# Splitting the down-projection of a mixture of experts into three rounded products, two chunks behind the up-projection

**Trace summary.** One profiled execution on the slowest core, in us unless ns is written; L12 is line 12 of the kernel. 1 busy time (PEld: TensorE's weight loads), 2 busy tenths in 40 slices (PEclk: granted clock), 3 DMA queues, 4 the chain that ended last, 5 costly groups with the idle time before them and its releaser, 6 DMA issues.

```text
span 606.5 us, 6310 instructions
## 1 busy us (share of the span) xinstructions
PE 495.2 (82%) x2060; PEld 341.3 (56%) x2060; DVE 406.2 (67%) x939; ACT 230.8 (38%) x449; POOL 199.7 (33%) x133
## 2 busy tenths in 40 slices
PE   4867678789888999899898995885686678999894
PEld 3545455557666666555564662564554446677572
DVE  3989988977775454362555338787988976743454
ACT  3341554435534343364342432443442345302102
POOL 3215633353432325224242224552143334400001
PEclk9986999979997999899997998997987979899998
DMA  8900000000000000000003000000000000000000
GB/s 324 400 4 0 1 1 1 0 1 1 2 0 1 0 2 0 0 1 18 1 1 138 1 0 1 1 0 2 1 1 0 0 1 1 1 0 1 0 2 35
DMA packets 3055, 14.27 MB, mean 24 GB/s; under 512 B 720, under 2 KB 1104, under 8 KB 2640
## 3 DMA queue, kind: packets, MB, share of 16 engines
q1 hardware_dynamic: 2016, 12.97, 5.4%
q10 hardware_dynamic: 1008, 0.91, 0.5%
HBM read 13.35 MB, written 0.52 MB: 23 GB/s over the span
## 4 chain that ended last, share of the span: by engine, by line
PE 53%; DVE 27%; ACT 10%; issue 6%; POOL 2%; DMA 1%; POOLq 0%; SPq 0%; DVEq 0%; ACTq 0%
PE TB L1362 9%; PE SC L1236 7%; PE MB L1265 5%; DVE mx L954 4%; PE SC L1337 4%; PE SC L1336 4%; PE SC L1335 4%; DVE probs L960 4%; ACT probs L691 3%; PE TB L1252 3%; PE SC L1399 2%; PE SC L1401 2%; PE SC L1400 2%; ACT PT L702 2%; DVE PT L1100 2%
## 5 line engine op out<-in xcount | busy, mean ns | idle before, releaser
L572 POOL TENSOR_TENSOR probs<-probs,rden 128x1232 f32<-128x1232 f32 x32 | 72.3, 2258 | 163.1 <-DVE rden L974 163.1
L1100 DVE SCALAR_TENSOR_TENSOR PT<-SC,col,PT 128x512 f32<-128x512 f32 x64 | 48.0, 749 | 80.7 <-ACT PT L748 61.6
L1236 PE MATMUL SC<-Kp,xnT 128*128 128x385 f32 (+1 forms) x192 | 92.8, 595 | 6.3 <-ACT xnT L685 2.9
L1252 PE MATMUL TB<-sqw,probs 128*128 128x128 f32 x320 | 50.6, 293 | 47.5 <-ACT PT L702 34.8
L691 ACT ACTIVATE probs<-probs 128x770 f32<-128x770 f32 x64 | 42.2, 710 | 99.7 <-DVE probs L960 99.7
L1362 PE MATMUL TB<-PT,w 128*128 128x512 f32 x128 | 69.0, 621 | 10.6 <-DVE PT L1100 10.6
L1265 PE MATMUL MB<-PT,Vp 128*128 128x256 f32 (+1 forms) x320 | 74.8, 391 | 0.0
L1335 PE MATMUL SC<-x_part,w_hi 128*128 128x512 f32 x128 | 73.8, 576 | 0.0
L1252 PEld LDWEIGHTS TB<-sqw,probs 128*128 128x128 f32 x320 | 37.2, 145 | 64.1 <-ACT PT L702 42.4
L748 ACT ACTIVATE PT<-SC,col 128x512 f32<-128x512 f32 x64 | 43.9, 687 | 74.8 <-PE SC L1337 74.8
L1265 PEld LDWEIGHTS MB<-PT,Vp 128*128 128x128 f32 (+1 forms) x320 | 63.4, 199 | 14.4 <-issue 6.0
(11 more groups left out here) (186 smaller groups left out, 768.1 us busy)
## 6 DMA issues: line engine op xcount, KB each, us to landing
w<-w_in SPq DMA_DIRECT2D x1, 4096.0 KB, 15.1
kv<-kv_in SPq DMA_DIRECT2D x4, 512.0 KB, 8.1
w<-w_in SPq DMA_DIRECT2D x1, 2048.0 KB, 19.6
kv<-w_in SPq DMA_DIRECT2D x1, 2048.0 KB, 7.6
sqw<-sqw_in SPq DMA_DIRECT2D x1, 808.0 KB, 12.4
x<-x_in SPq DMA_DIRECT2D x1, 512.0 KB, 3.8
out<-x SPq DMA_DIRECT2D x2, 256.0 KB, 2.0
row<-row_in ACTq DMA_DIRECT2D x1, 378.5 KB, 6.8
```

Source lines behind the costliest of these rows:

```text
L572: pool.tensor_tensor(pv, pv, rden[:, k % 3, :].rearrange("p (h a) -> p h a", a=1) .broadcast_to([P, H, SK]), ALU.mult).then_inc(probs_read ...
L1100: dve.scalar_tensor_tensor(out=gg[:, j % 2, :], in0=SC[2 * (j % 2)][:, :], scalar=col[:, bass.ds(e * 2 * FT + (COL["b1"][0] + j), 1)], in1 ...
L1236: ins = pe.matmul(dst, q, Kp[l % 2][:, u * B // U, SK * h0:SK * h1], start=True, stop=not masked)
L1252: ins = pe.transpose(TB[n % 2][0:m, P * (c - c0):P * (c - c0) + P], probs[:, k % 3, k0:k0 + m], ident)
```

**Starting point.**

- median of 3 runs: 608.83 us
- the profiled execution, its span: 606.5 us
- TensorE busy: 495.2 us (82%)
- VectorE busy: 406.2 us (67%)
- ScalarE busy: 230.8 us (38%)
- GpSimd busy: 199.7 us (33%)

**Task.**

```python
h12 = x @ W1[e] + b1[e]              # 128 -> 1024, as two halves
g   = h12[..., :512] * gelu(h12[..., 512:])
y   = g @ W2[e] + b2[e]              # 512 -> 128: the down-projection
out += share[e] * y                  # share is 0 for experts not chosen
```

**Patch.** The down-projection becomes three fp32r products as well: high weight by high gate, high weight by low gate, low weight by high gate. ScalarE copies the gates and the down-weights to fp32r (`gate_high`, `down_high`), VectorE subtracts for the low part of the gates (`gate_low`), GpSimd for that of the weights (`down_low`). The down-projection of a chunk is issued two chunks behind its up-projection. VectorE's loop over experts is written out, with the weighing of the expert before in the third chunk (j == 2) of the next expert, behind that chunk's gate and the subtraction.

```diff
--- before.py
+++ after.py
@@ -216,11 +216,12 @@
         o.extend(rest.pop(0))
 
     u = U - 1
+    o.append(("w2split",))
     weave([("moe1", 0, e, e + 1) for e in range(E)],
           [[], [("xt", 3, u - 1), ("backT", 1, u), ("back", 1, u)] + stats(3, u), apply(3, u) + [("convk",)], [("r1", 1)], [("r1b", 1)],
            [("r2", 1), ("r3", 1)], [("xsplit", 1), ("r3x", 1)], [("r3b", 1)]])
     o.append(("r4", 1))
-    weave([("moe1", 1, 0, 1), ("moe1", 1, 1, 2), ("moe1", 1, 2, 3), ("moe1", 1, 3, 4), ("moe1", 1, 4, 8)],
+    weave([("moe1", 1, e, e + 1) for e in range(E)],
           [[], [("back1", 0)] + stats(4, 0) + [("back1", 1)] + stats(4, 1), apply(4, 0) + apply(4, 1), [("conv3a",)], [("conv3b",), ("kvT", 3)]])
     rest = attentions([2, 3], {(0, "a"): [("back1", 2)] + stats(4, 2) + [("back1", 3)] + stats(4, 3),
                                (0, "b"): [("ln_apply", 4, 2)],
@@ -373,6 +374,9 @@
         hT = scr[0:64, 1, :]
         w3 = kv[:, 0:E * F1].rearrange("p (e f) -> p e f", e=E)
         wo3 = sb("wo3", [P, FT, P])
+        g_hi = sb("g_hi", [P, 2, SQ], F32R)
+        g_lo = sb("g_lo", [P, 2, SQ], F32R)
+        w2_hi1 = sb("w2_hi1", [P, F1], F32R)
 
 
         with ExitStack() as attention:
@@ -385,7 +389,9 @@
         w_hi = sb("w_hi", [P, 2, 2 * F1], F32R)
         sb("gap_v", [P, B * HK - 4 * F1])
         w_lo = sb("w_lo", [P, 2, 2 * F1], F32R)
-        sb("gap_k", [P, B * HK - 4 * F1 + HK])
+        w2_lo = sb("w2_lo", [P, 2, F1], F32R)
+        w2_hi0 = sb("w2_hi0", [P, F1], F32R)
+        sb("gap_k", [P, B * HK - 4 * F1 + HK - 3 * F1])
         x_part = sb("x_part", [P, B, HK], F32R)
         x_hi = [x_part[:, b, 0:SQ] for b in range(B)]
         x_lo = [x_part[:, b, SQ:2 * SQ] for b in range(B)]
@@ -410,6 +416,10 @@
         ld_w3 = sem("ld_w3")
         w_high = sem("w_high")
         w_split = sem("w_split")
+        w2_high = sem("w2_high")
+        w2_split = sem("w2_split")
+        gh_ready = sem("gh_ready")
+        gl_ready = sem("gl_ready")
         x_split = sem("x_split")
         w3_high = sem("w3_high")
         w3_split = sem("w3_split")
@@ -556,6 +566,14 @@
                 pool.tensor_tensor(w_lo[:, m % 2], w1[:, m % E, :], w_hi[:, m % 2].bitcast(F32),
                                    ALU.subtract).then_inc(w_split, 1)
 
+            def down_low(m):
+
+                pool.wait_ge(w2_high, m + 1)
+                if m >= 2:
+                    pool.wait_ge(y_step, FT * (m - 1))
+                pool.tensor_tensor(w2_lo[:, m % 2, :], w2[:, m % E].rearrange("p f n -> p (f n)"),
+                                   (w2_hi0, w2_hi1)[m % 2][:, :].bitcast(F32), ALU.subtract).then_inc(w2_split, 1)
+
             for item in ORDER:
                 kind = item[0]
                 if kind in ("ln_stats", "r1", "norm3"):
@@ -603,6 +621,7 @@
                     for e in range(e0, e1):
                         if E * b + e + 1 < B * E:
                             low_part(E * b + e + 1)
+                            down_low(E * b + e + 1)
                         add(e, e % 2, e == 0)
                 elif kind == "w3split":
                     at = slice(item[1] * E // 4, (item[1] + 1) * E // 4)
@@ -613,6 +632,8 @@
 
                     pool.wait_ge(scores_full, 3 * nth("S", 1, U - 1, UT - 1))
                     low_part(0)
+                elif kind == "w2split":
+                    down_low(0)
 
         @block.scalar
         def _(act):
@@ -630,6 +651,20 @@
             def high_part(m):
 
                 act.activation(w_hi[:, m % 2], w1[:, m % E, :], ACT.Copy).then_inc(w_high, 1)
+
+            def down_high(m):
+
+                if m >= 2:
+                    act.wait_ge(y_step, FT * (m - 1))
+                act.activation((w2_hi0, w2_hi1)[m % 2][:, :], w2[:, m % E].rearrange("p f n -> p (f n)"),
+                               ACT.Copy).then_inc(w2_high, 1)
+
+            def gate_high(n):
+
+                act.wait_ge(g_ready, n + 1)
+                if n >= 2:
+                    act.wait_ge(y_step, n - 1)
+                act.activation(g_hi[:, n % 2, :], gg[:, n % 2, :], ACT.Copy).then_inc(gh_ready, 1)
 
             for item in ORDER:
                 kind = item[0]
@@ -753,8 +788,14 @@
 
                                     act.wait_ge(ytmp_ready, m - 1)
                                 act.activation(pbc[:, m % 2, :], ps[:, :], ACT.Copy).then_inc(evac_act, 1)
-                            elif j == 1 and m + 1 < B * E:
+                            if n > FT * E * b:
+                                gate_high(n - 1)
+                            if j == 1 and m + 1 < B * E:
                                 high_part(m + 1)
+                            if j == 2 and m + 1 < B * E:
+                                down_high(m + 1)
+                            if e == E - 1 and j == FT - 1:
+                                gate_high(n)
                 elif kind == "mrow":
                     _, l, b = item
 
@@ -775,6 +816,10 @@
 
                     filled(act, ("vp", 2, B - 1, 2))
                     high_part(0)
+                elif kind == "w2split":
+                    act.wait_ge(pt_full, 3 * nth("T", 1, U - 1, UT - 1))
+                    act.wait_ge(scores_full, 3 * nth("S", 1, U - 1, UT - 1))
+                    down_high(0)
                 elif kind == "moe3" and item[3] == E:
                     b = item[1]
                     for f in range(FT):
@@ -1079,40 +1124,41 @@
                 elif kind == "moe1":
                     _, b, e0, e1 = item
 
-                    def weigh(e, par, copied):
-
-                        dve.wait_ge(y_step, FT * e + (FT * E * b + FT))
-                        dve.wait_ge(evac_act, copied)
-
-                        if not (b == 0 and e0 < 3 and e1 < E):
-                            dve.wait_ge(acc_done, e + (E * b - 1))
-                        dve.scalar_tensor_tensor(out=ytmp[:, par, :], in0=TB[par][:, :],
-                                                 scalar=col[:, bass.ds(e + COL["b2"][0], 1)], in1=pbc[:, par, :],
-                                                 op0=ALU.add, op1=ALU.mult).then_inc(ytmp_ready, 1)
-
-                    def expert(e, par, before):
-
-
+                    def weigh(e):
+
+                        m = E * b + e
+                        dve.wait_ge(y_step, FT * (m + 1))
+                        emptied(dve, ("bc1", b, e))
+                        if m >= 2:
+                            dve.wait_ge(acc_done, m - 1)
+                        dve.scalar_tensor_tensor(out=ytmp[:, m % 2, :], in0=TB[m % 2][:, :], scalar=colv("b2", e),
+                                                 in1=pbc[:, m % 2, :], op0=ALU.add,
+                                                 op1=ALU.mult).then_inc(ytmp_ready, 1)
+
+                    def gate_low(n):
+
+                        dve.wait_ge(gh_ready, n + 1)
+                        if n >= 2:
+                            dve.wait_ge(y_step, n - 1)
+                        dve.tensor_tensor(g_lo[:, n % 2, :], gg[:, n % 2, :], g_hi[:, n % 2, :].bitcast(F32),
+                                          ALU.subtract).then_inc(gl_ready, 1)
+
+                    for e in range(e0, e1):
                         for j in range(FT):
-                            dve.wait_ge(gelu_ready, FT * e + (FT * E * b + j + 1))
-                            if not (b == 0 and e0 == 0 and j < 2):
-                                dve.wait_ge(y_step, FT * e + (FT * E * b + j - 1))
-                            dve.scalar_tensor_tensor(out=gg[:, j % 2, :], in0=SC[2 * (j % 2)][:, :],
-                                                     scalar=col[:, bass.ds(e * 2 * FT + (COL["b1"][0] + j), 1)],
-                                                     in1=gel[:, j % 2, :], op0=ALU.add,
-                                                     op1=ALU.mult).then_inc(g_ready, 1)
-                            if j == 0 and before is not None:
-                                weigh(e - 1, 1 - par, before)
-
-                    if e1 - e0 > 1:
-                        taken = USE["bc1", b, e0][2] - e0
-                        with dve.Fori(e0, e1, 2) as e:
-                            expert(e, 0, e + (taken - 1))
-                            expert(e + 1, 1, e + taken)
-                    else:
-                        expert(e0, e0 % 2, USE["bc1", b, e0 - 1][2] if e0 else None)
+                            n = FT * (E * b + e) + j
+                            dve.wait_ge(gelu_ready, n + 1)
+                            if n >= 2:
+                                dve.wait_ge(gl_ready, n - 1)
+                            dve.scalar_tensor_tensor(out=gg[:, n % 2, :], in0=SC[2 * (n % 2)][:, :],
+                                                     scalar=colv("b1", 2 * FT * e + j), in1=gel[:, n % 2, :],
+                                                     op0=ALU.add, op1=ALU.mult).then_inc(g_ready, 1)
+                            if n > FT * E * b:
```

(39 more changed lines are left out.)

**Forecast.** TensorE sets the pace before the change; afterwards GpSimd's order was expected to stall it between experts. Stalls of 57 us, less 20 of vanished waits, plus 9 for the clock give +46: 655 us, range 632 to 678.

**Effect.** New time over old: 1.1187, so slower.

The changed kernel takes 682.37 us (median of three runs, 680.41 to 682.70) against 608.83 before: 1.1187 times as long, with a 95% interval of 1.1145 to 1.1229. It is 73.5 us slower.

What follows compares the result with a forecast made beforehand.

Steps and rivals of the forecast that it cites:

- The main cause: GpSimd at expert boundaries: the low part of the up-weights follows a later add; an expert takes about 13.6 instead of 9.21 us.
- the splits would cost about 1 us per expert: Before the late add: about 1 us for the longer split behind an expert's first chunk.
- 20 us of old waits would vanish: Layer 1's experts: of 26 us of waits for interleaved work, 20 us vanish in the new stalls.
- by 11 us in the prediction: TensorE, 64 chunks: three rounded products (0.69 us) replace the f32 down-projection (0.86), gaining 0.17 a chunk, 11 us in all.
- the gate's row, 0.75: VectorE's subtraction and weighing in the chain between experts: each at most a gate's 0.75 us.
- 57 us of stalls: Boundaries between experts: 4.4 us more at 13 of them, not behind a batch's first expert nor the last; 57 us.
- 9 for the clock: TensorE behind the stalls of nearly 4 us each: a lower granted clock for some microseconds, about 9 us more.
- 13.6 us: One expert's time: about 7.0 us in series with hand-overs, 5.6 of projections before, about 1 for the longer split.
- the 26 us: Layer 1's experts before the change: 173 us against 147 for 16 experts at 9.21; the 26 us are waits for interleaved work.

**Why the prediction had the direction and the cause, and too small a size.**

The prediction was 655 us with a range of 632 to 678; the kernel took 682.4, 73.5 more than before. The main cause is the one that it named, a low part of the weights that comes too late for TensorE: 37.5 us went away when that alone was put right. But that is half of the loss. The step that failed is the other one, that the splits would cost about 1 us per expert and that 20 us of old waits would vanish: the splits cost about 38 us where nothing hid them, and in this kernel 24.3 us of new waits took the place of 10.6 us of old ones.

**The main cause: GpSimd's order, with the weighing moved late.** The prediction said that the weighing in the third chunk makes the add late, that the low part of the up-weights stands behind the add in GpSimd's program, and that TensorE waits for it at the expert boundaries. The trace shows this step by step: in an expert without interleaved work the ScalarE copy that the low part needs was done at 411.14, and the low part started at 415.65, right behind the add of 414.43; TensorE was idle for 3.65 us in front of an expert's up-projection. The Trainium skill, "PSUM — Partial Sum Buffer", section "Engine vs sequencer instructions", calls GpSimd's queue strictly first in, first out; the trace agrees, with those 4.5 us. With the low part put ahead of the add, and nothing else, the time fell from 682.4 to 644.9 us. The kernel before, with only the weighing moved to the third chunk, took 661.7 us, beside 611.0 without that move. Both ways show that this order matters, by 37 to 51 us. The likely reason that the two figures differ is that in the changed kernel waits of the split hide behind the same idle time: TensorE waited 14.6 us for low gates in it, and 28.6 once the low part came in time.

**The splits, hardly counted.** The prediction allowed about 1 us per expert for the longer way through the split, inside the wait for the low part, and put nothing for the other chunks. That step failed. With the order mended the kernel was still 5.5% slower than before, and with the splits taken out as well it took 607.1 us, the time before. So the splits cost about 38 us net where nothing else hides them, though TensorE's own work got cheaper, by 11 us in the prediction: three products 0.23 us apart, 0.69 us, instead of 0.86 us in f32. Two parts of these 38 can be told apart:

- About 16 us: GpSimd's subtractions hold up VectorE, above all its subtraction for the low gates. That one reads two operands from SBUF; it took 0.68 us alone and up to 2.85 us when it started while GpSimd was at its low part, and then ended about 0.55 us behind GpSimd. With GpSimd's subtractions cut to 16 columns, part of the computation left out, the time went from 644.9 to 629.1 us and TensorE's wait for low gates from 28.6 to 17.8. Of the 15.1 us that VectorE's busy time in the stage lost, about 9 are the subtraction's and about 6 those of other operations. The gate itself, with one operand in PSUM, took 0.75 us before and after, GpSimd at work or not. The prediction priced the subtraction by the gate's row, 0.75, and so priced its work and not its waits.
- About 22 us, from 629.1 to 607.1: in the main the longer way itself. GELU, gate, ScalarE's copy and VectorE's subtraction come one after the other, each behind the same engine's work for the next chunk, and TensorE still waited 17.8 us for low gates in that kernel; a quiet expert took 9.58 us instead of 9.21. That difference is 6 us for 16 experts, an estimate; the two profiled executions lie 27 us apart, 19 of them in the stage, 6 behind it and 2 ahead. So most of it lies in experts with interleaved work of other stages, which shares VectorE, and outside the stage; how it divides was not tried, nor was a distance of three chunks.

**The sum, term by term.** It was 57 us of stalls (4.4 us at 13 boundaries between experts), 20 off for waits that vanish in them, and 9 for the clock: +46. The two profiled spans differ by 74. An expert was put at 13.6 us, and at 14.3 with its share of the clock (9 us over 13 boundaries); it measures 14.77, where a quiet expert took 9.21 before, because the low part took 2.79 us where it met VectorE's subtraction, not 2.38, and because the up-projection behind each idle time ran at the lower clock, its six products in 2.7 us instead of 1.39. At 13 boundaries that would make 13 x (14.77 - 9.21) = 72 us instead of 66. The stage grew by 65, so of the waits for interleaved work about 7 us net vanished and not 20: the term that was off most. It took all of the 26 us by which the stage was longer than 16 quiet experts for waits; but TensorE was idle for only 12.3 us of that stage, 10.6 of them waiting for gates, so no more than that could vanish. Those waits went, and in the changed kernel it waited 14.6 us for low gates and 9.7 for normalised tokens from VectorE; 33.9 us were for the low part, at 10 boundaries. And 9 us, 3.5 ahead of the stage and 5.5 behind it, had no term at all; part of the first is that the kernel's first key projection started at 10.0 us instead of 7.7, before any work that changed, and about 2 of the second are normalisations that GpSimd held up. No experiment looked for the cause of the rest; with nothing split the stage began as late, at 194.8 us, and the time behind it was that of before, 242.2 and 242.3 us. These three make 6 + 13 + 9 = 28 us, which is what was missing.

**The clock.** The prediction expected a lower clock behind each stall of about 4 us. It came behind most: after 3.65 us of idle time the granted clock was 0.50 and products followed 0.43 us apart for about 3 us, then 0.23; after one stall of 3.15 us it stayed at 1.00. The Trainium skill, "TensorE: Matmul & The Clock Gate", section "Wait — 56ns, not 53.3ns?", gives 426.7 ns from start to start for 512 columns at 1.2 GHz, and 215.7 at 2.4; the trace agrees on the first with 0.43 us and is a little slower on the second with 0.23. TensorE's busy time in the stage rose from 160.6 to 176.2 us, although its products take less time at full clock.

**What to carry to other kernels.**

When a consumer is moved later in one engine's program, look at what stands behind its own consumer in the next engine's queue: here a weighing two chunks later pushed an add, and the add pushed a weight preparation that had been ready to start 4.5 us earlier. A cheaper product on the engine that sets the pace is paid for by the engines that prepare its operands; count their steps as a way from end to end against the distance that hides it, and not as busy shares, which only went from 67% to 71% for VectorE and stayed at 33% for GpSimd here. Before giving VectorE and GpSimd subtractions of two SBUF operands in the same stretch, take the time of one that overlaps the other from a trace.

**What the runs showed of the hardware.**

A VectorE subtraction of two 128x512 f32 operands in SBUF, 0.68 us alone, took 2.79 us when it started 0.12 us behind a GpSimd subtraction of 2.36 us, and 1.71 us when it started in the middle of one; the other way round, a GpSimd subtraction that began during VectorE's took 2.79 us instead of 2.34. They do not share the time; one waits for the other. In the four kernels with split gates all 85 subtractions for the low gates that took over 0.72 us ended 0.53 to 0.57 us behind a GpSimd operation. The Trainium skill, "SBUF — State Buffer", section "🔬 SBUF: two separate sides", says this of a VectorE operation with two SBUF inputs against a GpSimd operation that reads SBUF: an exclusive lock for the whole instruction. The trace agrees, but for the last 0.55 us or so of VectorE's 0.68, which ran after GpSimd had ended in both cases, so that a start-up of about 0.1 us seems to overlap. A small operation showed no such hold-up: a subtraction that started 0.10 us behind a GpSimd operation on 128x2 elements of 0.70 us (`rstd`) took 0.68 us, as if alone.

The same hold-up met VectorE's normalisations of 128x128 in SBUF, with one tensor operand and two scalars per partition: 0.34 us at the median, 2.23 us when one started 0.10 us behind a GpSimd product of 2.25 us. The profile counts the time held as busy time of the operation that waits. VectorE's gates, with one operand in PSUM, took 0.74 to 0.75 us each, beside GpSimd too.
